# A five-layer graph GRU on eight cores: gate products for one graph at a time or for two

## The edit

Units 2m and 2m + 1 (one layer of two graphs) now form a pair. Their p, h, r, z, z·h and candidate lie beside one another in tiles of 512 columns, and each gate matmul takes both at once; in layer 0 the products with h stay at 256 columns each, in halves of the shared bank. The sigmoid of z is one instruction of 512 columns; the sigmoid of r and all VectorE and GpSimd work stay at 256. i_n of both graphs has one bank, and the candidate is formed in an SBUF tile instead of in PSUM. The transposes get a second bank. All five engines' orders are written anew.

```diff
-        h = per(B, "h", [P, N])
-        h_hi, h_lo = per(B, "h_hi", [P, N], F32R), per(B, "h_lo", [P, N], F32R)
-        p_hi, p_lo = per(B, "p_hi", [P, N], F32R), per(B, "p_lo", [P, N], F32R)
-        r_g, z_g, rhn, zh = (per(B, n, [P, N]) for n in ("r_g", "z_g", "rhn", "zh"))
+        h2x = per(2, "h2x", [P, 2 * N])
+        h_hi2, h_lo2 = per(2, "h_hi2_", [P, 2 * N], F32R), per(2, "h_lo2_", [P, 2 * N], F32R)
+        p_hi2, p_lo2 = per(2, "p_hi2_", [P, 2 * N], F32R), per(2, "p_lo2_", [P, 2 * N], F32R)
+        r_g2, z_g2, rhn2, zh2, cand2 = (per(2, n, [P, 2 * N]) for n in ("r_g2_", "z_g2_", "rhn2_", "zh2_", "cand2_"))
...
-        ps_t, ps_r, ps_z, ps_hn = bank("ps_t"), bank("ps_r"), bank("ps_z"), bank("ps_hn")
-        ps_p, ps_in = [bank("ps_p0"), bank("ps_p1")], [bank("ps_in0"), bank("ps_in1")]
+        ps_r, ps_z, ps_hn, ps_in = bank("ps_r"), bank("ps_z"), bank("ps_hn"), bank("ps_in")
+        ps_t, ps_p = [bank("ps_t0"), bank("ps_t1")], [bank("ps_p0"), bank("ps_p1")]
...
+            def first_gate_h(o, q, k):
+
+                c = graph(k)
+                nc.tensor.matmul(half(o, k), tile(v_hi, q), of(h_hi2, c), start=(k % 2 == 0), stop=False)
+                nc.tensor.matmul(half(o, k), tile(v_lo, q), of(h_hi2, c), start=False, stop=False)
+                return nc.tensor.matmul(half(o, k), tile(v_hi, q), of(h_lo2, c), start=False, stop=(q == 2 and k % 2 == 1))
...
+            def gate_h(o, q, m, stop):
+
+                nc.tensor.matmul(o[:], tile(v_hi, q), h_hi2[pair(m)][:], start=True, stop=False)
+                nc.tensor.matmul(o[:], tile(v_lo, q), h_hi2[pair(m)][:], start=False, stop=False)
+                return nc.tensor.matmul(o[:], tile(v_hi, q), h_lo2[pair(m)][:], start=False, stop=stop)
+
+            def gate_p_hi(o, q, m, start):
+
+                l = m // 2
+                pe.wait_ge(p_hi_done, 2 * m + 2)
...
+            def new_p(m):
+                if m:
+                    pe.wait_ge(cand_done, 2 * m)
...
             def add_in(k):
-                a = ps_in[k % 2][:, 0:N]
-                dve.wait_ge(in_ready, k + 1)
+                c = graph(k)
+                dve.wait_ge(in_ready, k // 2 + 1)
                 dve.wait_ge(rhn_done, k + 1)
-                nc.vector.tensor_tensor(a, a, rhn[graph(k)][:], ALU.add).then_inc(cand_done, 1)
+                nc.vector.tensor_tensor(of(cand2, c), half(ps_in, k), of(rhn2, c), ALU.add).then_inc(cand_done, 1)
...
-                nc.vector.scalar_tensor_tensor(a, z_g[graph(k)][:], 1.0, a, ALU.subtract, ALU.mult).then_inc(zn_done, 1)
+                nc.vector.scalar_tensor_tensor(a, of(z_g2, graph(k)), 1.0, a, ALU.subtract, ALU.mult).then_inc(zn_done, 1)
...
-                nc.vector.tensor_tensor(h[c][:], zh[c][:], ps_in[k % 2][:, 0:N], ALU.subtract).then_inc(h_done, 1)
+                nc.vector.tensor_tensor(of(h2x, c), of(zh2, c), of(cand2, c), ALU.subtract).then_inc(h_done, 1)
```

The end of the orders, TensorE first, then VectorE:

```diff
-            new_p(17); z_p(17); flip_end(0); r_h(18); r_hi(18); r_lo(18); hn(18); gather_hi(19); gather_lo(19)
-            new_p(18); z_h(18); z_p(18); flip_end(1); hn(19); r_h(19); r_hi(19); r_lo(19); z_h(19); z_p(19)
-            new_p(19); flip_end(2); keep_up(2); conv_g(0); keep_up(1); flip_last(0); keep_up(1); flip_last(1)
+            new_p(8); flip(19); gather_hi(18); gather_lo(18); z_h(9); gather_hi(19); gather_lo(19)
+            hn(9); flip_end(0); r_h(9); flip_end(1); r_hi(9); r_lo(9); z_p(9); new_p(9)
+            keep_up(2); flip_end(2); flip_last(0); keep_up(1); conv_g(0); keep_up(1); flip_last(1)
...
-            moments2(0); reset_h(18); scale2(0); negate_mean2(0); add_in(18); p_low(19); conv_x2(1)
-            new_part(18); stats2(1); new_h(18); reset_h(19); moments2(1); add_in(19); conv_x2(2); scale2(1)
-            negate_mean2(1); stats2(2); last_new_part(0); moments2(2); last_new_h(0); scale2(2)
-            last_new_part(1); negate_mean2(2); last_new_h(1); last_x2(0); last_x2(1); last_stats2(0)
+            new_part(17); new_h(16); new_h(17); p_low(18); p_low(19); conv_x2(0); stats2(0)
+            moments2(0); conv_x2(1); scale2(0); reset_h(18); reset_h(19); add_in(18); stats2(1)
+            add_in(19); new_part(18); negate_mean2(0); new_h(18); moments2(1); last_new_part(0)
+            scale2(1); negate_mean2(1); last_new_h(0); conv_x2(2); stats2(2); moments2(2)
+            scale2(2); last_new_part(1); last_new_h(1); negate_mean2(2); last_x2(0); last_x2(1)
```

More of the change, by code:

```diff
@@ L31, in layer, with pair @@
         return k // B
+    def pair(m):
+        return m % 2
     ctx = ExitStack()
@@ L85, in build @@
         unread = per(B * K, "unread", [P, N])
-        ps_t, ps_r, ps_z, ps_hn = bank("ps_t"), bank("ps_r"), bank("ps_z"), bank("ps_hn")
-        ps_p, ps_in = [bank("ps_p0"), bank("ps_p1")], [bank("ps_in0"), bank("ps_in1")]
[L93 to L99, removed]
+        ps_r, ps_z, ps_hn, ps_in = bank("ps_r"), bank("ps_z"), bank("ps_hn"), bank("ps_in")
+        ps_t, ps_p = [bank("ps_t0"), bank("ps_t1")], [bank("ps_p0"), bank("ps_p1")]
+        unite_after = [None, 2, 6, 10, 14]
+        u_bank = [ps_in] + [ps_t[k % 2] for k in unite_after[1:]]
+        end_t, end_g, end_y = [ps_t[0], ps_t[1], ps_t[0]], [ps_p[0], ps_p[1], ps_p[0]], [ps_hn, ps_r, ps_z]
+        last_t, last_g, last_y = [ps_t[1], ps_in], [ps_p[1], ps_p[0]], [ps_t[0], ps_t[1]]
         in_x, in_adj, in_adj_t = (by_graph(n) for n in ("in_x", "in_adj", "in_adj_t"))
@@ L145, in tile, with of, half @@
             return a[:, t * P:(t + 1) * P]
+        def of(a, c):
+            return a[c // 2][:, (c % 2) * N:(c % 2 + 1) * N]
+        def half(a, k):
+            return a[:, (k % 2) * N:(k % 2 + 1) * N]
         block = ctx.enter_context(nc.Block())
@@ L220, in flip @@
                     pe.wait_ge(h_done, k - B + 1)
[L221 to L225, removed]
+                if k - 2 in unite_after:
+                    pe.wait_ge(u_lo_done, unite_after.index(k - 2) + 1)
+                elif k >= 2:
+                    pe.wait_ge(t_lo, k - 1)
+                src = of(h2x, c) if layer(k) else h0[c]
                 for t in range(K):
-                    last = nc.tensor.transpose(tile(ps_t, t), tile(src, t), ident[:])
+                    last = nc.tensor.transpose(tile(ps_t[k % 2], t), tile(src, t), ident[:])
                 last.then_inc(t_ready, 1)
@@ L236, in gather_hi @@
                     pe.wait_ge(t_hi, k + 1)
[L237 to L241, removed]
+                if k >= 2:
                     pe.wait_ge(p_lo_done, k - 1)
                 for i in range(K):
-                    nc.tensor.matmul(p_bank[k][:, 0:N], tile(n_hi[c], i), edge[c][:, i * N:(i + 1) * N],
+                    nc.tensor.matmul(ps_p[k % 2][:, 0:N], tile(n_hi[c], i), edge[c][:, i * N:(i + 1) * N],
                                      start=(i == 0), stop=False)
@@ L253, in gather_lo @@
                 for i in range(K):
-                    last = nc.tensor.matmul(p_bank[k][:, 0:N], tile(n_lo[c], i), edge[c][:, i * N:(i + 1) * N],
+                    last = nc.tensor.matmul(ps_p[k % 2][:, 0:N], tile(n_lo[c], i), edge[c][:, i * N:(i + 1) * N],
                                             start=False, stop=(i == K - 1))
                 last.then_inc(p_ready, 1)
[L258 to L267, removed]
@@ L269, in gate_h @@
-            def gate_h(o, q, k, stop):
-                c = graph(k)
[L272 to L280, removed]
-                    pe.wait_ge(u_hi_done, l + 1)
-                    pe.wait_ge(u_lo_done, l + 1)
-                nc.tensor.matmul(o[:, 0:N], tile(u_hi[l], q), p_hi[c][:], start=start, stop=False)
-                nc.tensor.matmul(o[:, 0:N], tile(u_lo[l], q), p_hi[c][:], start=False, stop=False)
@@ L286, in gate_p_lo @@
[L286 to L324, removed]
+            def first_split(k):
+                pe.wait_ge(t_lo, k + 1)
+                pe.wait_ge(t_hi, k + 1)
+                pe.wait_ge(v_hi_done, 1)
+                pe.wait_ge(v_lo_done, 1)
@@ new lines, in first_gate_h, with first_hn @@
+            def first_gate_h(o, q, k):
+                c = graph(k)
+                nc.tensor.matmul(half(o, k), tile(v_hi, q), of(h_hi2, c), start=(k % 2 == 0), stop=False)
+                nc.tensor.matmul(half(o, k), tile(v_lo, q), of(h_hi2, c), start=False, stop=False)
+                return nc.tensor.matmul(half(o, k), tile(v_hi, q), of(h_lo2, c), start=False, stop=(q == 2 and k % 2 == 1))
+            def first_hn(k):
+                first_split(k)
+                if k == 2:
+                    pe.wait_ge(rhn_done, 2)
+                last = first_gate_h(ps_hn, 2, k)
+                if k % 2:
+                    last.then_inc(hn_ready, 1)
@@ new lines, in first_r_h, with first_z_h, split_of @@
+            def first_r_h(k):
+                first_split(k)
+                if k == 2:
+                    pe.wait_ge(r_done, 2)
+                first_gate_h(ps_r, 0, k)
+            def first_z_h(k):
+                first_split(k)
+                if k == 2:
```

(123 more changed lines are left out.)

137 lines of the change are left out of this document (41 added, 96 removed).

## The program it belongs to

```python
h = maximum(layernorm(x), 0)
A = (adj != 0)
for l in range(5):
    m = h @ weight[l]
    agg = einsum('bij,bid->bjd', A, m)
    gi, gh = agg @ w_ih.T + b_ih, h @ w_hh.T + b_hh
    r = sigmoid(i_r + h_r)
    z = sigmoid(i_z + h_z)
    n = tanh(i_n + r * h_n)
    h = (1 - z) * n + z * h
x = x + h * nodemask
h = maximum(layernorm(x), 0)
d = (adj.sum(-1) + 1e-5) ** -0.5
x = x + (d[:, None] * adj * d[None, :]) @ (h @ w_conv) + bias
```

## The kernel as it stood

| what | before |
|---|---|
| time, median of 3 runs | 82.52 us (82.41 to 82.69) |
| span of the profiled execution, slowest core (cores 79.1 to 80.2) | 80.2 us |
| TensorE (PE) busy | 75.2 us, 94% |
| VectorE (DVE) busy | 64.1 us, 80% |
| ScalarE (ACT) busy | 58.7 us, 73% |
| GpSimd (POOL) busy | 44.1 us, 55% |
| granted TensorE clock | 1.00 |

### One profiled run, no edit

One profiled execution on the slowest core, in us unless ns is written; L12 is line 12 of the kernel. 1 busy time (PEld: TensorE's weight loads), 2 busy tenths in 40 slices (PEclk: granted clock), 3 DMA queues, 4 the chain that ended last, 5 costly groups with the idle time before them and its releaser, 6 DMA issues.

```text
span 80.2 us, 1910 instructions; the slowest of 8 cores (79.1 to 80.2 us)
## 1 busy us (share of the span) xinstructions
PE 75.2 (94%) x572; PEld 71.6 (89%) x572; DVE 64.1 (80%) x202; ACT 58.7 (73%) x163; POOL 44.1 (55%) x71
## 2 busy tenths in 40 slices
PE   4996899999999999999999999999999999999970
PEld 4995799989989999989999989999999999778850
DVE  0455998999689799777889799678897999998560
ACT  6143489998789879857888998879797674857810
POOL 4055518992921583614830933588763477776920
PEclk9999999999999999999999999999999999999999
DMA  0959999500000000000000000000000000000052
GB/s 13 213 124 307 280 296 306 229 8 4 0 4 0 0 0 8 4 0 0 0 0 0 8 0 0 0 0 12 0 0 0 0 0 0 0 0 8 0 189 73
DMA packets 2889, 4.19 MB, mean 52 GB/s; under 512 B 320, under 2 KB 1600, under 8 KB 2880
## 3 DMA queue, kind: packets, MB, share of 16 engines
q1 hardware_dynamic: 2736, 3.94, 16.9%
q10 hardware_dynamic: 144, 0.13, 0.5%
HBM read 3.55 MB, written 0.52 MB: 51 GB/s over the span
## 4 chain that ended last, share of the span: by engine, by line
PE 76%; DVE 10%; DMA 6%; issue 4%; SPq 2%; DVEq 0%
DMA xs<-x 6%; PE ps_p L244 6%; PE ps_p L254 6%; PE ps_t L227 5%; PE ps_t L208 3%; PE ps_in L288 3%; PE ps_in L283 3%; PE ps_z L272 3%; PE ps_in L284 3%; PE ps_r L272 3%; PE ps_hn L272 3%; PE ps_hn L273 3%; PE ps_hn L274 3%; PE ps_r L283 3%; PE ps_r L274 3%
## 5 line engine op out<-in xcount | busy, mean ns | idle before, releaser
L799 POOL TENSOR_TENSOR zh<-z_g,h 128x256 f32<-128x256 f32 x20 | 14.9, 746 | 13.2 <-ACT z_g L465 12.9
L792 POOL TENSOR_TENSOR h_lo<-h,h_hi 128x256 fp32r<-128x256 f32 x16 | 11.8, 737 | 9.3 <-ACT h_hi L453 9.2
L605 DVE SCALAR_TENSOR_TENSOR rhn<-ps_hn,wr,r_g 128x256 f32<-128x256 f32 x20 | 9.6, 481 | 1.9 <-ACT r_g L459 1.0
L459 ACT ACTIVATE r_g<-ps_r,b_rz 128x256 f32<-128x256 f32 x19 | 9.0, 474 | 2.1 <-PE ps_r L288 2.1
L465 ACT ACTIVATE z_g<-ps_z,b_rz 128x256 f32<-128x256 f32 x19 | 9.0, 475 | 2.0 <-PE ps_z L288 1.9
L612 DVE TENSOR_TENSOR ps_in<-ps_in,rhn 128x256 f32<-128x256 f32 x20 | 8.6, 428 | 1.1 <-PE ps_in L288 0.4
L470 ACT ACTIVATE ps_in<-ps_in,wr 128x256 f32<-128x256 f32 x20 | 8.9, 445 | 0.7 <-DVE ps_in L612 0.7
L618 DVE SCALAR_TENSOR_TENSOR ps_in<-z_g,ps_in 128x256 f32<-128x256 f32 x19 | 8.1, 425 | 1.4 <-ACT ps_in L470 1.3
L598 DVE TENSOR_TENSOR p_lo<-ps_p,p_hi 128x256 fp32r<-128x256 f32 x20 | 8.4, 419 | 0.7 <-ACT p_hi L449 0.6
L449 ACT ACTIVATE p_hi<-ps_p 128x256 fp32r<-128x256 f32 x20 | 7.7, 386 | 1.2 <-PE ps_p L254 0.8
L244 PE MATMUL ps_p<-edge,n_hi 128*128 128x256 f32 x40 | 8.6, 296 | 0.0
(11 more groups left out here) (148 smaller groups left out, 261.5 us busy)
## 6 DMA issues: line engine op xcount, KB each, us to landing
adjs<-adj SPq DMA_DIRECT2D x4, 256.0 KB, 6.1
adjts<-adj_t SPq DMA_DIRECT2D x4, 256.0 KB, 7.7
xs<-x SPq DMA_DIRECT2D x4, 128.0 KB, 4.3
out<-y SPq DMA_DIRECT2D x3, 128.0 KB, 1.8
wf<-w_first SPq DMA_DIRECT2D x1, 256.0 KB, 5.8
wm<-w_rest SPq DMA_DIRECT2D x1, 256.0 KB, 6.7
wt<-w_tail SPq DMA_DIRECT2D x1, 196.0 KB, 7.0
wr<-w_recur SPq DMA_DIRECT2D x1, 195.0 KB, 2.7
```

Source lines behind the costliest of these rows:

```text
L459: nc.scalar.activation(r_g[graph(k)][:], r_bank[k][:, 0:N], ACT.Sigmoid, bias=b_rz[:, 0:1]).then_inc(r_done, 1)
L605: nc.vector.scalar_tensor_tensor(rhn[c][:], ps_hn[:, 0:N], b_hh[:, 2:3], r_g[c][:], ALU.add, ALU.mult).then_inc(rhn_done, 1)
L792: nc.gpsimd.tensor_tensor(h_lo[c][:], h[c][:], h_hi[c][:].bitcast(F32), ALU.subtract).then_inc(h_lo_done, 1)
L799: nc.gpsimd.tensor_tensor(zh[c][:], z_g[c][:], h[c][:], ALU.mult).then_inc(zh_done, 1)
```

## Expected

The prediction took TensorE to bound the layers, busy in all 10.00 of 10 us in both stretches shown. It summed 82.5 - 2.1 + 1.5 + 0.8 = 82.7 us, in a range of 81.0 to 84.3.

## On the chip

The kernel now needs 8.3% more time.

The kernel became slower: 89.41 us median (89.18 to 90.05, 4 runs) against 82.54 us, a ratio of 1.083 with a 95% interval of 1.078 to 1.089, or about 6.9 us.

A forecast was written before the change was run, and what follows sets the result against it.

The forecast's parts named there:

- wider matmuls: Gate matmuls on TensorE: 324 become 162 wide ones, saving some 13 ns per instruction, some 2.1 us of TensorE work.
- longer tail: Behind the last gates: units 18 and 19 come together, adding three VectorE operations and a second sigmoid, 1.5 us longer.
- TensorE waits in the layers: In the layers, especially layer 0: elementwise steps of two graphs arrive at once, so TensorE should wait, 0.8 us.
- the likeliest case: Whole kernel: it becomes slower, chance 0.48, against 0.39 for faster and 0.13 for within 0.3%.
- the price of the candidate in SBUF: VectorE in the layers: two operations a unit read SBUF alone, some 0.1 us a unit or 0.4 us a layer more.

## Looking back

### Why the prediction was wrong

Forecast were 82.7 us (81.0 to 84.3), the sum of 82.5 - 2.1 (wider matmuls) + 1.5 (longer tail) + 0.8 (TensorE waits in the layers). Measured were 89.4. The direction of the likeliest case held, the size didn't, and the step that failed most is the price of the candidate in SBUF: it was counted as 0.1 us a unit of additional VectorE load, inside the 0.8 us, and the collision that it brought cost some 3.6 us.

**Main cause: VectorE and GpSimd collide over the candidate in SBUF.** It cost about 3.6 of the 6.9 us. The update (z - 1)·n now has two SBUF inputs, and so has GpSimd's z·h, which the same sigmoid of z releases. The update took 425 ns before and 678 after on the mean, 0.93 us where GpSimd started 0.03 us ahead. With z·h cut to 8 of 256 columns the update returned to 426 ns, still out of SBUF, and the kernel went from 1.083 to 1.040 of the time before; the same cut in the kernel before changed nothing (1.002). With the candidate in SBUF as the only change to the kernel before, the time rose by 2.0 us (84.38 us), the slower tanh included. In the one pair where VectorE's update began before GpSimd's second product, it took 0.42 us and GpSimd's two products 1.65 instead of 1.43. The Trainium skill says this in "SBUF — State Buffer", section "SBUF: two separate sides": a VectorE operation with two SBUF inputs and a GpSimd operation that reads SBUF hold the shared ports exclusively, whichever starts first for its whole instruction. The traces agree for GpSimd operations of 256 columns. They don't for a GpSimd operation of 8 columns, recorded as 1.65 us long, beside which an update with two SBUF inputs took its 0.41 us.

**The candidate in SBUF, as predicted.** I priced it at 0.1 us a unit, from a group of VectorE operations with SBUF inputs at 477 ns against one with a PSUM input at 410. Measured on the mean, the update costs 0.25 us a unit more, the last subtraction 0.06, and the tanh on ScalarE 0.07. The 477 ns were the mean of four operations in the first 20 us. Three of them take 0.42 to 0.45 us, and one 0.62:

```profile
15.50 0.62 DVE L582 SCALAR_TENSOR_TENSOR n_lo<-h,n_hi 128x256 fp32r<-128x256 f32 x1
```

It begins while GpSimd's z·h is running (0.93 us from 14.91 us). So reading two SBUF tiles had next to no price of its own on VectorE, and what I took for one was this same collision, already in the trace of the kernel before and thinned out by the mean. And I charged the cost as VectorE load, where it lies on each pair's path from z to h.

**The wider matmuls.** I took 13 ns as paid per instruction, the rest of 0.12 us after 256 columns at 2.4 GHz, and expected 0.226 us for 512 columns, 2.1 us in all. Measured were 0.233 us, against 0.237 for two of 256 at the 0.1185 us spacing of the trace before: some 4 ns for each of 162, 0.6 us. Most of what I took for a fixed cost grows with the columns. The Trainium skill, in "TensorE: Matmul & The Clock Gate", section "Wait — 56ns, not 53.3ns?", puts the fixed cost of a back-to-back matmul at about 2.5 ns, by which the gain would be an estimated 0.4 us. The trace is near that in the difference, though its 0.233 us for 512 columns is above the page's 0.216. With every wide matmul split in two again the kernel took 88.56 us, no more than with the wide ones: in the kernel after, TensorE no longer sets the time of the layers.

**Waits of TensorE in the layers.** 0.8 us were forecast from the pair's latency. On a core with full clock the stretch up to the last r became 2.5 us longer, though the matmuls gave back some; with z·h cut short it is 0.4 us shorter than before on that core and 0.8 us on the mean of the eight. So the other pair hides nearly all of the pair's latency as long as the update is short, and the layers lost time to the collision.

**The tail.** 1.5 us were forecast: units 18 and 19 are updated together behind the last gates. From the last matmul for r to the last piece of h it became 2.7 us longer, of which 2.1 remain with z·h cut short. The mechanism was right and its size too small. I counted three more operations of 0.4 to 0.5 us and a sigmoid, and let part of them hide. In fact four operations of the first graph now stand there (r·h_n, the sum, the update and the last subtraction, 0.41 to 0.48 us each), and VectorE is never idle (2.00 of 2 us from 72 to 74), so that nothing hides. The other 0.5 us is the collision again: an operation of 2 columns takes 0.68 us beside GpSimd's z·h instead of 0.16. Bringing the last h 1.8 us nearer to the last r only made what follows 1.9 us longer.

**Left out: the clock.** The longer tail leaves TensorE idle for 1.76 us in one piece, and on four of eight cores the granted clock then fell to 0.50. With idle-filling products in that gap the clock stayed up and the kernel took 87.45 us, 1.4 us less by the ratios (1.066 against 1.083). In the traces the fall lengthens the way from the last h to the last computation from 6.28 to 7.39 us, by 1.1 us. It is the consequence of the bunching at the end, and the slowest core pays it.

**The pieces.** On a core with full clock the span became 5.5 us longer (79.6 to 85.1). Of these 3.4 went with z·h cut short, and 2.1 stayed: 2.1 longer from the last r to the last h, 0.3 longer behind it, and 0.4 shorter in the layers. On the slowest core the span became 7.2 us longer, and the additional 1.7 us are about 1.1 of clock and some 0.7 of a longer wait for the output at the very end, whose cause stays open. The pieces were measured one at a time, so what they add up to is an account and not a run. A kernel with pairs and the candidate in PSUM wasn't tried: the kernel after uses all eight banks, and in the shared bank of i_n ScalarE's tanh of one graph and VectorE's sum of the other would fall together, at a price that no run here shows.

### What to carry to other kernels

Before an operand is moved from PSUM to SBUF, look at which engine does what at that moment: a VectorE operation with two SBUF inputs waited for a GpSimd operation of its own size that reads SBUF, and most surely where one semaphore released both. Look at the single durations of a group and not only at its mean: one long one among equals tells of a wait. Take a per-instruction cost from the distance between starts at two sizes and not from one size and the nominal clock. Batching two units takes work off the issue side and puts the second unit's whole update behind the last matmul; where the tail isn't hidden, count it in full, and look at whether the matmul engine's idle time there drops its clock.

### What the runs showed of the hardware

- The collision adds up to 0.6 us to a VectorE operation of 0.43 us (256 float32 columns; 1.02 us at most), and costs GpSimd up to 0.2 us where VectorE is first. It also stretched a tensor_scalar of 2 columns, with a single tensor input, from 0.16 to 0.68 us. Beside GpSimd operations of 8 columns (0.2 us and 1.65 us long) updates of 256 columns kept 0.41 to 0.45 us.
- Without a collision, ScalarE's operation of 256 float32 columns differs by where it reads and writes, VectorE's doesn't: the tanh took 511 ns from SBUF to SBUF against 445 from PSUM to PSUM, while the update took 426 against 425 (z·h cut short) and the last subtraction 412 against 411 (medians).
- The same TensorE gap, 1.76 to 1.79 us in one piece, brought the granted clock down on cores 1, 4, 5 and 7 and not on 0, 2, 3 and 6 of the same execution. With z·h cut short the gap was 1.2 us, and the clock still fell on five of the eight cores.
